# Product groups of 64 patches, a second GELU that writes pixel by pixel, and conv1 in one piece behind conv2

## The chip, the cores and the metric

The kernel runs on one core of a Trainium2 chip. It is one program written by hand for five engines: PE (TensorE, matmuls), DVE (VectorE), ACT (ScalarE), POOL (GpSimd) and SP (SyncE, which issues most DMAs). Engines run side by side and wait for each other by semaphores only. The metric is the device time of the whole program in microseconds (us).

## What is computed

Sixteen images of 3 x 112 x 112 are cut into 7 x 7 patches of 16 x 16 pixels, 784 patches in all. Each patch goes through a small convolution net, becomes a token of 192 numbers, and the 784 tokens go through attention and a mixture of experts. Cut to what the change touches, with `x` the normalised patches (784, 3, 16, 16):

```python
x = _conv2d(x, conv1_w, conv1_b)              # 3 -> 64 channels, 3x3
residual = x
x = gelu(_group_norm(x, gn1_g, gn1_b))        # 32 groups of 2 channels
x = _conv2d(x, rconv1_w, rconv1_b)            # 64 -> 64, 3x3
x = gelu(_group_norm(x, gn2_g, gn2_b))
x = _conv2d(x, rconv2_w, rconv2_b)            # 64 -> 64, 3x3
x = residual + x
x = _conv2d(x, proj_w, proj_b, stride=16)     # the whole patch -> 192 numbers
tokens = x.reshape(16, 49, 192) + row_emb + col_emb
```

Behind it stand two rounds of attention with layer norms, and the experts; the change touches only how the tokens are handed to them.

## The kernel before, and what sets its order

The third convolution and the projection are both linear, so the kernel folds them ahead of time into one matrix `wc` (64 channels x 256 pixels by 192), and does the same with conv1 for the residual. What is left for each patch is: conv1, norm, gelu1, conv2 (the reference's `rconv1`), norm, gelu2, and a product of gelu2's 64 x 256 values with `wc`. Float32 values are split into two float16 parts, a high and a low one.

**Slots.** The patches are worked on in 98 slots of 8 (`OCTS`; two halves of the partitions, each with 4 patches, `QN`). `slots` (L201) writes the order of each engine: slots 0 to 10 written out, then a loop of 6 turns with 14 slots each, then 95 to 97 written out. In slot n:

- PE (`pe_step`, L447): conv2 of slot n in two parts. `conv2(n, s, (0,))` are the terms with the high image (18 rounds of four matmuls of 64 x 64 weights, L419, the first nine with the high weights and the second nine with the low), then conv1 of slot n + 3 into its first bank (L399), then `conv2(n, s, (1,))`, the low image (9 rounds), then conv1 into its second bank. Then a seventh of a product group (L438 high by high and low weights, 384 columns; L442 low by high, 192 columns), or in slots 1 to 7 the residual for one block of tokens (L387). Ahead of the last pair of the product PE waits, for the next slot, for high1's image and for gelu2, which has to have read the banks that conv2 writes next (`images`, L403).
- DVE (`dve_step`, L803): `coefs` (L785 to L789) turns the variances of the last slot into the scale and shift `gn`; at some slots `take` (L800) adds a finished product group into the tokens `res`; then `stats1` for conv1's first bank (L742, two instructions), `stats2` for conv2's banks (L749, four), `stats1` for the second bank (L742, two); then `front` (L756 to L778), a chain of small steps that ends in the variances `vv`. L756 has two SBUF inputs of 128 x 16.
- POOL (`pool_step`, L858): `power` (L843), variance to the power -1/2; then, when `gn` is there, `low1` (L849), the low part of gelu1 for conv2's image, and `low2` (L855), the low part of gelu2 for the product.
- ACT (`act_step`, L594): `gelu1` of slot n + 2 (L566, four instructions), `gelu2` of slot n - 1 (L576, four), `high1` (L584) and `high2` (L591), the high parts.
- SP (`sp_step`, L292): `load_im` (L259), the patches for conv1, when conv1's second bank of two slots on is done; then `swap` (L289), four DMAs that bring gelu2's values from `g2r` (channels and patches) to `g2s` (channels of one half of the pixels on each half of the partitions), when low2 has freed `g2s`.

Norm coefficients of both GELUs are made in one chain: `gn` made in slot n serves gelu1 of slot n + 2 and gelu2 of slot n - 1.

**Product groups.** `HG` = 56 patches make a group, 7 slots (`GO`), 14 groups (`NHG`). A group has 64 pairs of pixels; a pair is two pixels side by side in two column halves of PE, at 56 of 64 columns. `QP` deals the 64 pairs to seven slots, 10 or 9 each. The groups' sums stand in one PSUM bank, `accp`; `take` moves them to `res` (56 partitions of each half, 7 blocks). The last groups run behind the slots. The tower then reads `res` through two DMAs (L954) into `h_tok`, 112 tokens in each of 7 blocks.

**Layouts.** gelu2 writes `g2r[channel, patch, pixel]`, 256 neighbouring floats in each instruction. high2 and low2 read `g2s[channel, s, patch, pixel]` with the patch innermost, floats 128 apart, and write `g2_h` and `g2_l` with 56 patches innermost.

## Time and profile before

| | us |
|---|---|
| median of 3 runs (lowest, highest) | 1573.35 (1570.19, 1576.75) |
| the profiled execution | 1577.12 |
| its span, first to last instruction | 1575.3 |
| busy: PE / DVE / ACT / POOL | 1400.4 / 926.5 / 890.9 / 661.2 |
| mean granted TensorE clock | 0.942 |
| 240 to 1122 us (the slots): busy PE / DVE / ACT / POOL | 856.9 / 541.0 / 628.5 / 612.2 of 882 |

All times in the rows below are from this one profiled execution. A row of the timeline has the start, the time until the end of the last of its instructions, the engine, the line and what it writes and reads; "x4" means four instructions merged, and the brackets say how long the engine had been idle and for whom. Two instructions of one engine can overlap, so the distance between starts says more than the duration. The clock 1.00 is 2.4 GHz.

### The profile page before, as it was taken

How to read it: one execution, taken by the hardware profiler on the slowest of the kernel's cores; microseconds unless marked ns; L12 is line 12 of the kernel's file. 1: busy time of each engine (PE TensorE's matmuls, PEld its weight loads, DVE VectorE, ACT ScalarE, POOL GpSimd, SP SyncE). 2: the span in 40 equal slices, each digit the busy share in tenths (PEclk: the TensorE clock that was granted, in tenths of full speed). 3: DMA queues.
4: the chain of work that ended last, by engine and by line, in shares of the span. 5: the costliest groups of instructions: out<-in, count | busy, mean ns of one | idle time of the engine just before them, and what ended most of it. 6: DMA issues, size and time to landing. Idle time of an engine off the chain costs nothing. (4 is left out here: it accounts for less than half of the span.)

```text
span 1575.3 us, 52152 instructions
## 1 busy us (share of the span) xinstructions
PE 1400.4 (89%) x21051; PEld 870.6 (55%) x21051; DVE 926.5 (59%) x2979; ACT 890.9 (57%) x1489; POOL 661.2 (42%) x311
## 2 busy tenths in 40 slices
PE   2899979999999989999999999999775487799996
PEld 1677745555555555555555555555454356566674
DVE  6555735666656655665665665566405636766764
ACT  5444436776767776776776776777512124435532
POOL 3000025777766776676776776776610000000000
PEclk9999979999999999999999999999887587799997
DMA  4747333444434443443443444344250010012100
GB/s 109 223 138 184 95 103 95 101 105 110 108 99 101 112 105 98 109 107 97 104 111 99 106 106 106 98 108 99 56 136 15 1 31 2 15 47 60 30 0 16
DMA packets 137907, 139.72 MB, mean 89 GB/s; under 512 B 13366, under 2 KB 120110, under 8 KB 137648
## 3 DMA queue, kind: packets, MB, share of 16 engines
q1 hardware_dynamic: 136976, 133.38, 32.8%
q8 instruction: 174, 2.85, 0.8%
q10 hardware_dynamic: 704, 3.05, 0.6%
q14 instruction: 53, 0.43, 0.1%
HBM read 75.44 MB, written 10.48 MB: 55 GB/s over the span
## 5 line engine op out<-in xcount | busy, mean ns | idle before, releaser
L419 PE MATMUL bank<-imgs,r_h 64*64 64x450 f16 (+2 forms) x7056 | 409.9, 374 | 20.5 <-issue 17.4
L566 ACT ACTIVATE g<-bank,gn 128x256 f32<-128x256 f32 x392 | 189.0, 563 | 244.6 <-DVE gn L789 244.6
L843 POOL TENSOR_TENSOR vv<-vv,expo 128x8 f32<-128x8 f32 x101 | 165.2, 1636 | 380.9 <-DVE vv L776 380.9
L419 PEld LDWEIGHTS bank<-imgs,r_h 64*64 64x64 f16 x7056 | 193.4, 108 | 191.5 <-issue 68.2
L855 POOL TENSOR_TENSOR mid<-g2s,mid 128x1024 f16<-128x1024 f32 x98 | 263.9, 2693 | 6.5 <-ACT mid L591 5.0
L438 PE MATMUL bank<-big,mid 128*56 128x384 f16 x1792 | 233.7, 328 | 14.3 <-POOL mid L855 10.8
L849 POOL TENSOR_TENSOR imgs<-g,imgs 128x1024 f16<-128x1024 f32 x98 | 209.0, 2133 | 84.6 <-DVE gn L789 84.6
L442 PE MATMUL bank<-big,mid 128*56 128x192 f16 x1792 | 221.8, 247 | 0.0
L419 PE MATMUL bank<-imgs,r_l 64*64 64x480 f16 (+2 forms) x3528 | 202.2, 370 | 0.0
L591 ACT ACTIVATE mid<-g2s 128x1024 f16<-128x1024 f32 x98 | 198.2, 2022 | 2.7 <-DMA g2s<-g2r 2.7
L576 ACT ACTIVATE g2r<-bank,gn 128x256 f32<-128x256 f32 x392 | 190.1, 582 | 14.5 <-DMA g2s<-g2r 14.3
L749 DVE BATCH_NORM_STATS2 stat<-bank 128x6 f32<-128x256 f32 x392 | 139.3, 418 | 90.5 <-PE bank L419 90.5
L1226 POOL TENSOR_TENSOR ln_r<-ln_r,expo 112x7 f32<-112x7 f32 x4 | 5.9, 1479 | 395.1 <-DVE ln_r L1248 395.1
L742 DVE BATCH_NORM_STATS2 stat<-bank 128x6 f32<-128x256 f32 x392 | 147.5, 418 | 38.1 <-PE bank L399 37.6
L419 PEld LDWEIGHTS bank<-imgs,r_l 64*64 64x64 f16 x3528 | 107.3, 108 | 79.4 <-issue 2.9
L349 PE MATMUL bank<-imgs,mid 64*64 64x480 f16 (+3 forms) x2592 | 139.4, 370 | 0.0
L438 PEld LDWEIGHTS bank<-big,mid 128*56 128x56 f16 x1792 | 100.3, 107 | 68.7 <-issue 16.9
L785 DVE TENSOR_TENSOR gn<-vv,gamma 128x8 f32<-128x8 f32 x101 | 16.9, 167 | 186.5 <-POOL vv L843 170.1
L349 PEld LDWEIGHTS bank<-imgs,mid 64*64 64x64 f16 x2592 | 105.5, 108 | 31.4 <-issue 0.8
L584 ACT ACTIVATE imgs<-g 128x1024 f16<-128x1024 f32 x98 | 106.5, 1087 | 12.5 <-PE bank L419 12.5
L1102 PE MATMUL bank<-q_T,w1s 96*128 96x392 f16 x576 | 101.0, 333 | 8.4 <-DVE w2s L1327 6.7
L442 PEld LDWEIGHTS bank<-big,mid 128*56 128x56 f16 x1792 | 100.0, 107 | 8.6
(184 smaller groups left out, 1723.7 us busy)
## 6 DMA issues: line engine op xcount, KB each, us to landing
g2s<-g2r SPq DMA_DIRECT2D x392, 128.0 KB, 2.5
im<-x_dram SPq DMA_DIRECT2D x294, 134.7 KB
g<-in_proj SPq DMA_DIRECT2D x48, 256.0 KB, 4.4
w<-in_w SPq DMA_DIRECT2D x16, 576.0 KB, 5.3
z_dram<-g2s SPq DMA_DIRECT2D x96, 54.0 KB
mid<-z_dram SPq DMA_DIRECT2D x6, 864.0 KB, 10.3
x_dram<-big ACTq DMA_DIRECT2D x2, 1488.4 KB, 10.8
big<-in_x SPq DMA_DIRECT2D x3, 784.0 KB, 7.5
```

The lines of the kernel that those rows point to most:

```text
L349: mm = pe.matmul(o[:, :, lo:hi, xl:xh], w[CH * r:CH * r + CH, t, :], img(s, part)[CH * r:CH * r + CH, :, 8 * h + lo + dy - 1:8 * h + hi + ...
L419: mm = pe.matmul(o[:, :, lo:hi, xl:xh], w[CH * r:CH * r + CH, t, :], img(s, part)[CH * r:CH * r + CH, 2 * h:2 * h + 2, lo + dy - 1:hi + dy ...
L438: pe.matmul(accp[at, 0:2 * E], g2_h[s][:, q, :], wc[:, q, :, :], start=(i == 0), stop=(i == HALF // 2 - 1), skip_group_check=True)
L442: mm = pe.matmul(accp[at, 0:E], g2_l[s][:, q, :], wc[:, q, 0, :], start=False, stop=(i == HALF // 2 - 1), skip_group_check=True)
L566: op = act.activation(g1[s][:, k, :], c1p[s][k // 2][:, (k % 2) * PIX:(k % 2) * PIX + PIX], ACT.Gelu, bias=gn[s][:, 1, 0, k:k + 1], scale= ...
L576: op = act.activation(g2r[:, k, :], cab[s][k // 2][:, (k % 2) * PIX:(k % 2) * PIX + PIX], ACT.Gelu, bias=gn[1 - s][:, 1, 1, k:k + 1], scal ...
L591: act.activation(g2_h[gs][:, :, at:at + NBAT], g2s[:, s].rearrange("p n q -> p q n"), ACT.Copy)\
L742: op = dve.bn_stats(st[k][:, 0, 2 * q + n, :], c1p[k][q][:, n * PIX:n * PIX + PIX])
L749: op = dve.bn_stats(st[k][:, 1, m, :], cab[1 - k][m // 2][:, (m % 2) * PIX:(m % 2) * PIX + PIX])
L843: pool.tensor_tensor(vv[:, 2], vv[:, 1], expo[:, 0:2 * QN].rearrange("p (l n) -> p l n", l=2), ALU.pow)\
L849: pool.tensor_tensor(img(s, 1).rearrange("p n r q -> p (n r q)"), g1[s][:, :, :].rearrange("p n q -> p (n q)"), img(s, 0).rearrange("p n r ...
L855: pool.tensor_tensor(g2_l[gs][:, :, at:at + NBAT], g2s[:, s].rearrange("p n q -> p q n"), g2_h[gs][:, :, at:at + NBAT], ALU.subtract).then ...
```

## The change

Four things, in one diff.

1. `HG` becomes 64: 12 groups of 8 slots and a thirteenth of 16 patches (2 slots). Every slot does 8 pairs of a 64-patch group. The thirteenth has its own product behind the slots (`last_product`), four pixels side by side in four column strips of 32, and its own take of 8 steps one behind the other. The loop becomes 4 turns of 16 slots, with 19 slots written out ahead of it and 15 behind it. The residual is made for blocks of 64 and one of 16, and `res` now holds 128 tokens in a block, so the handoff to the tower takes 13 DMAs, 7 on SP and 6 on ACT.
2. gelu2 writes `g2r[channel, pixel, patch]`: each of its four instructions writes one float in every four. `g2s` has the four patches of a half innermost, so high2 and low2 read four neighbouring floats at a time. A swap DMA moves one run of 512 floats in each partition where it moved four of 128.
3. conv2 is no longer cut: all 27 rounds, then both banks of conv1. The wait for low1's image stands ahead of conv2.
4. DVE does stats2 first, then both pairs of stats1.

```diff
-HG = GT // 2
-NHG = TOK // HG
+HG = CH
+NHG = -(-TOK // HG)
...
-        g2r = sb("g2r", [128, QN, PIX])
-        g2s = sb("g2s", [128, 2, NBAT, HALF])
+        g2r = sb("g2r", [128, PIX, QN])
+        g2s = sb("g2s", [128, 2, 2, HALF, QN])
...
-            for u in range(11):
+            for u in range(19):
                 step(0, u)
-            with eng.Fori(0, 6) as i:
-                for j in range(14):
-                    step(i, 11 + j)
-            for u in range(95, OCTS):
+            with eng.Fori(0, 4) as i:
+                for j in range(2 * GO):
+                    step(i, 19 + j)
+            for u in range(19 + 8 * GO, OCTS):
                 step(0, u)
...
-                        sp.dma_start(g2s[CH * h:CH * h + CH, s, QN * top:QN * top + QN, :],
-                                     g2r[CH * top:CH * top + CH, :, HALF * h:HALF * h + HALF]).then_inc(p_sw, 16)
+                        sp.dma_start(g2s[CH * h:CH * h + CH, s, top],
+                                     g2r[CH * top:CH * top + CH, HALF * h:HALF * h + HALF, :]).then_inc(p_sw, 16)
...
                 pe.wait_ge(p_h1, n + 1)
                 need(pe, p_g2, n - 1)
-
-            def conv2(n, s, parts):
+                pe.wait_ge(p_img, n + 1)
+
+            def conv2(n, s):
...
+            def last_product():
+
+                nt = TOK - (NHG - 1) * HG
+                pe.wait_ge(p_l2, OCTS)
+                pe.wait_ge(p_take, (NHG - 1) * 4)
+                for q0 in range(0, HALF, 4):
+                    for j in range(4):
+                        pe.matmul(accp[32 * j:32 * j + nt, 0:2 * E], g2_h[0][:, q0 + j, 0:nt], wc[:, q0 + j, :, :],
+                                  start=(q0 == 0), stop=(q0 == HALF - 4), skip_group_check=True)
+                    for j in range(4):
+                        mm = pe.matmul(accp[32 * j:32 * j + nt, 0:E], g2_l[0][:, q0 + j, 0:nt], wc[:, q0 + j, 0, :],
+                                       start=False, stop=(q0 == HALF - 4), skip_group_check=True)
+                mm.then_inc(p_acc, 1)
...
-                conv2(n, s, (0,))
+                conv2(n, s)
                 c = (u - 3) % GO
-                pairs = list(range(QP[c], QP[c + 1]))
+                pairs = list(range(GO * c, GO * c + GO))
...
-                pe.wait_ge(p_img, n + 1)
                 if later:
-                    conv1(n + AHEAD, (u + AHEAD) % 2, 0, i * 7 + ((u + AHEAD) // 2 + 1))
-                conv2(n, s, (1,))
-                if later:
+                    conv1(n + AHEAD, (u + AHEAD) % 2, 0, i * GO + ((u + AHEAD) // 2 + 1))
                     conv1(n + AHEAD, (u + AHEAD) % 2, 1, 0)
...
-            product(NHG - 2, 0, list(range(QP[4], QP[7])))
-            product(NHG - 1, 1, list(range(HALF // 2)))
+            product(NHG - 3, 0, list(range(HALF // 2 - GO, HALF // 2)))
+            product(NHG - 2, 1, list(range(HALF // 2)))
+            last_product()
...
-                    op = act.activation(g2r[:, k, :], cab[s][k // 2][:, (k % 2) * PIX:(k % 2) * PIX + PIX], ACT.Gelu,
+                    op = act.activation(g2r[:, :, k], cab[s][k // 2][:, (k % 2) * PIX:(k % 2) * PIX + PIX], ACT.Gelu,
...
-                act.activation(g2_h[gs][:, :, at:at + NBAT], g2s[:, s].rearrange("p n q -> p q n"), ACT.Copy)\
+                act.activation(g2_h[gs][:, :, at:at + NBAT].rearrange("p q (t n) -> p q t n", n=QN),
+                               g2s[:, s].rearrange("p t q n -> p q t n"), ACT.Copy)\
...
+            def last_take():
+                nt = TOK - (NHG - 1) * HG
+                dve.wait_ge(p_acc, NHG)
+                for n in range(8):
+                    j, m = n % 4, n // 4
+                    dve.wait_ge(p_take, (NHG - 1) * 4 + n)
+                    dve.scalar_tensor_tensor(res[0:nt, NG - 1, :], accp[32 * j:32 * j + nt, m * E:m * E + E], 1.0 / (S * S),
+                                             res[0:nt, NG - 1, :], ALU.mult, ALU.add).then_inc(p_take, 1)
...
-                if u + AHEAD < OCTS:
-                    stats1(n + AHEAD, k, 0)
                 if 0 <= u < OCTS:
                     op = stats2(n, k)
                 if u + AHEAD < OCTS:
+                    stats1(n + AHEAD, k, 0)
                     op = stats1(n + AHEAD, k, 1)
...
+        cuts = sorted(set(range(0, TOK, GT)) | set(range(0, TOK, 128))) + [TOK]
+        PIECES = [(h_tok[t % GT:t % GT + e - t, t // GT, :], res[t % 128:t % 128 + e - t, t // 128, :])
+                  for t, e in zip(cuts, cuts[1:])]
...
-            for s in range(2):
-                sp.dma_start(h_tok[HG * s:HG * s + HG, :, :], res[CH * s:CH * s + HG, :, :]).then_inc(t_in, 16)
+            for dst, src in PIECES[0::2]:
+                sp.dma_start(dst, src).then_inc(t_in, 16)
...
+            for dst, src in PIECES[1::2]:
+                act.dma_start(dst, src).then_inc(t_in, 16)
```

PE, slot 10, written out ahead of the loop, before (`im_1` is conv1's input, `r_h` conv2's high weights, `big` holds `wc`, `mid` gelu2's parts). The middle of the slot:

```order
L419 MATMUL bank<-imgs,r_l 64x2x15x15 x4
L399 MATMUL bank<-im_1,c_w 64x512 x2
L419 MATMUL bank<-imgs,r_h 64x512 x4
L419 MATMUL bank<-imgs,r_h 64x2x15x15 x4
L419 MATMUL bank<-imgs,r_h 64x2x240 x4
L419 MATMUL bank<-imgs,r_h 64x2x15x15 x4
L419 MATMUL bank<-imgs,r_h 64x32x15 x8
L419 MATMUL bank<-imgs,r_h 64x2x15x15 x4
L419 MATMUL bank<-imgs,r_h 64x2x240 x4
L419 MATMUL bank<-imgs,r_h 64x2x15x15 x4
L399 MATMUL bank<-im_1,c_w 64x512 x2
L438 MATMUL bank<-big,mid 56x384 x2
```

The same stretch now, in a slot that has a product (the first is slot 11):

```order
L420 MATMUL bank<-imgs,r_h 64x2x240 x4
L420 MATMUL bank<-imgs,r_h 64x2x15x15 x4
L401 MATMUL bank<-im_1,c_w 64x512 x4
L436 MATMUL bank<-big,mid 64x384 x2
L440 MATMUL bank<-big,mid 64x192 x2
```

The conv1 pair that stood between conv2's second and third nine rounds has moved behind the third, and the product's pairs use 64 columns.

DVE, a slot with a residual block (its copy is the second row), before, from the coefficients to the first step of `front`:

```order
L789 TENSOR_TENSOR gn<-beta,vv 128x8
L735 COPY res<-bank 56x192 x2
L742 BN_STATS stat<-bank 128x6 x2
L749 BN_STATS stat<-bank 128x6 x4
L742 BN_STATS stat<-bank 128x6 x2
L756 TENSOR_TENSOR rr<-stat,sbias 128x2x8
```

And now:

```order
L802 TENSOR_TENSOR gn<-beta,vv 128x8
L749 COPY res<-bank 64x192 x2
L762 BN_STATS stat<-bank 128x6 x4
L755 BN_STATS stat<-bank 128x6 x4
L769 TENSOR_TENSOR rr<-stat,sbias 128x2x8
```

The two instructions of conv1's first bank (L742 before, L755 now) stood ahead of conv2's four and now stand behind them, directly ahead of `front`.

## Rows read from the trace of the kernel before

**Rows 1.** Timeline of POOL: start us, duration us, engine, line, output<-input [idle, for whom].

```profile
607.39 2.13 POOL L849 TENSOR_TENSOR imgs<-g,imgs 128x1024 f16<-128x1024 f32 x1 [0.79 <-DVE gn L789]
...
613.88 1.64 POOL L843 TENSOR_TENSOR vv<-vv,expo 128x8 f32<-128x8 f32 x1 [1.71 <-DVE vv L776]
616.30 2.13 POOL L849 TENSOR_TENSOR imgs<-g,imgs 128x1024 f16<-128x1024 f32 x1 [0.79 <-DVE gn L789]
618.40 2.68 POOL L855 TENSOR_TENSOR mid<-g2s,mid 128x1024 f16<-128x1024 f32 x1
```

**Rows 2.** Timeline of DVE, the same slot.

```profile
618.28 1.43 DVE L749 BATCH_NORM_STATS2 stat<-bank 128x6 f32<-128x256 f32 x4 [1.24 <-PE bank L419]
619.63 0.75 DVE L742 BATCH_NORM_STATS2 stat<-bank 128x6 f32<-128x256 f32 x2
620.40 0.71 DVE L756 TENSOR_TENSOR rr<-stat,sbias 128x16 f32<-128x16 f32 x1
```

**Rows 3.** Timeline, a slot with residual: DVE and POOL.

```profile
271.11 0.17 DVE L756 TENSOR_TENSOR rr<-stat,sbias 128x16 f32<-128x16 f32 x1
...
272.96 1.64 POOL L843 TENSOR_TENSOR vv<-vv,expo 128x8 f32<-128x8 f32 x1 [2.04 <-DVE vv L776]
```

**Rows 4.** Timeline of PE, a slot just behind a loop edge.

```profile
611.98 2.06 PE L419 MATMUL bank<-imgs,r_h 64*64 64x512 f16 x36
...
615.84 0.41 PE L399 MATMUL bank<-im,c_w 81*64 81x512 f16 x2
616.17 2.06 PE L419 MATMUL bank<-imgs,r_h 64*64 64x512 f16 x36
618.16 0.41 PE L399 MATMUL bank<-im,c_w 81*64 81x512 f16 x2
618.40 0.33 PE L438 MATMUL bank<-big,mid 128*56 128x384 f16 x2
...
620.71 1.65 PE L419 MATMUL bank<-imgs,r_h 64*64 64x512 f16 x28
```

**Rows 5.** Timeline, a later slot: POOL and PE.

```profile
696.89 2.13 POOL L849 TENSOR_TENSOR imgs<-g,imgs 128x1024 f16<-128x1024 f32 x1 [0.79 <-DVE gn L789]
...
700.74 0.35 PE L438 MATMUL bank<-big,mid 128*56 128x384 f16 x2 [0.15 <-ACT g2r L576]
...
701.10 2.06 PE L419 MATMUL bank<-imgs,r_h 64*64 64x512 f16 x36
```

**Rows 6.** Instructions of ACT by line: count, busy us, mean ns, idle; two stretches.

```profile
L591 ACT ACTIVATE mid<-g2s 128x1024 f16<-128x1024 f32 x88 | 178.2, 2025 | 0.0
L576 ACT ACTIVATE g2r<-bank,gn 128x256 f32<-128x256 f32 x348 | 168.8, 584 | 1.3 <-DMA g2s<-g2r 1.1
...
L584 ACT ACTIVATE imgs<-g 128x1024 f16<-128x1024 f32 x87 | 94.7, 1088 | 8.4 <-PE bank L419 8.4
...
L508 ACT ACTIVATE mid<-bank 128x112 f32<-128x112 f32 x42 | 8.7, 417 | 0.0
...
L548 ACT ACTIVATE mid<-bank 128x96 f32<-128x96 f32 x12 | 2.3, 253 | 0.2 <-PE bank L373 0.2
```

**Rows 7.** Timeline of POOL across a loop edge.

```profile
705.82 2.13 POOL L849 TENSOR_TENSOR imgs<-g,imgs 128x1024 f16<-128x1024 f32 x1 [0.79 <-DVE gn L789]
...
727.81 2.13 POOL L849 TENSOR_TENSOR imgs<-g,imgs 128x1024 f16<-128x1024 f32 x1 [0.76 <-DVE gn L789]
```

**Rows 8.** Timeline behind the slots, and by line one PE group of the tower.

```profile
1127.80 2.70 POOL L855 TENSOR_TENSOR mid<-g2s,mid 128x1024 f16<-128x1024 f32 x1 [0.79 <-DVE gn L789]
...
1140.87 0.53 PE L438 MATMUL bank<-big,mid 128*56 128x384 f16 x2 [10.77 <-POOL mid L855]
...
1158.35 1.53 DVE L800 SCALAR_TENSOR_TENSOR res<-bank,res 56x192 f32<-56x192 f32 x4 [26.69 <-PE bank L442]
1160.17 1.73 SPq L954 DMA_DIRECT2D h_tok<-res  x2
...
L1063 PE MATMUL bank<-prob_T,v2b 49*32 49x49 f32 x384 | 7.5, 239 | 1.0 <-ACT ctx_T L1186 1.0
```

61 lines of the change are left out of this document (32 added, 29 removed).

## The prediction

> **What bounds the kernel now.** I read the table above first. The 98 slots of the convolution loop, 240 to 1122 us, are more than half of the span; there PE is busy 856.9 of 882 us, 97%. That looks like a kernel bound by PE, but busy time can't tell "never waits" from "waits 0.2 us a slot". So I read the timeline of single slots, engine by engine, and looked for the closed chains that set the distance from one slot to the next.
>
> First chain, POOL with DVE. Low1 (L849) starts every 8.91 us, at 607.39 and 616.30 [rows 1]. From its start: low2 (L855) begins after 2.10 and runs 2.68, until 621.08. DVE's first small step, L756, starts at 620.40 but takes 0.71 and ends at 621.11, 0.03 behind low2 [rows 2]. Where low2 is already over, the same step takes 0.17 [rows 3]. So it is held until low2 ends. From its end to `power` (L843) are 1.68 (271.28 to 272.96) [rows 3], power takes 1.64, and from its end to the next low1 are 0.78 [rows 1]. Sum 2.10 + 2.68 + 0.03 + 1.68 + 1.64 + 0.78 = 8.91. This chain closes on itself and is exactly the slot.
>
> Second chain, PE alone. From conv2's start at 611.98 to the next at 620.71 are 8.73 with 9 pairs [rows 4], 8.77 for the mean of 9.14 pairs. That slot lies where PE catches up after a loop edge and waits for nobody. Later PE waits a little for gelu2 [rows 5].
>
> Third chain, through two slots: conv2 ends, statistics, coefficients, gelu1 and gelu2 on ACT, then the conv2 that needs the bank gelu2 read. It is shorter now, and it is the one that the change lengthens.
>
> **The chains after the change.** I take the start of low1, P, as the mark of the coefficients.
>
> PE: from conv2's start to its end are 6.18 (611.98 to 618.16). Its 27 rounds of four matmuls are cut by conv1's first bank: 18 rounds and a switch take 3.86 (to 615.84), conv1 0.33, 9 rounds and a switch 1.99 (616.17 to 618.16) [rows 4]. 9 rounds are then 1.87 and a switch 0.12; 27 rounds with one switch 5.73. Then both conv1 banks, 0.24 + 0.21, and the product: 9 pairs take 2.31 now (618.40 to 620.71), some 0.245 each and 0.11 for the switch; 8 take 2.07. Sum 8.25. PE alone gains 0.52 a slot against 8.77. This is what the change offers, and only that much if nobody else holds the slot.
>
> POOL with DVE: 6.23 + low2. Low2 now reads g2s at steps of one pixel row; after the change it reads four neighbouring floats. Its low bound is low1, the same 1024 elements read in order: 2.13 [rows 1]. Its high bound is no change, 2.68. I take 2.13 to 2.35, nearer low1, since what sets the two apart is the order of the reads. The chain then takes 8.36 to 8.58.
>
> Conv2 to gelu2: statistics start 0.12 behind conv2's end (618.16 to 618.28), take 1.35 until the next group, and that pair takes 0.77 until L756 [rows 2, 4]. The change moves conv1's first pair from ahead of stats2 to behind it: another 0.77. So 3.01 instead of 2.24. From L756 to P are, free of low2, 1.85 + 1.64 + 0.78 = 4.27 [rows 1, 3]. P to the next conv2 where PE waits for gelu2: 696.89 to 701.10, 4.21 [rows 5]. Round once through two slots: 5.73 + 3.01 + 4.27 + 4.21 = 17.22, so 8.61 a slot, plus half of what gelu2 loses by its new writes. Before the change the same sum is 6.18 + 2.24 + 4.27 + 4.21 = 16.90, 8.45 a slot: hidden under 8.91. It becomes the bound.
>
> **Gelu2's writes.** It stops writing 256 neighbouring floats and writes one float every 16 bytes. The nearest row is L508, ACT copying 112 columns to floats 28 bytes apart: 417 ns. L548 copies 96 in order in 253, and from L548 to L584 (1088 for 1024) a column costs 0.90, so 112 in order would take 267; the steps cost 150 ns, 1.34 ns each. But 42 such copies keep ACT busy only 8.7 us, 0.207 apart, 1.85 ns a column, which for 256 columns is 0.474; gelu2's four stand 0.485 apart already (168.8 over 348) [rows 6]. So I expect no loss between them, and the last one to end 256 x 1.34 = 0.34 later. Low bound 0. High bound: each element pays what a stepped read pays in high2 against high1, (2025 - 1088) / 1024 = 0.92 ns, on all 1024: 0.94 [rows 6]. I take 0.34, the row of stepped writes itself. The slot is 8.61 + 0.17 = 8.78, or 0.13 less than now.
> On this the Trainium skill, page "SBUF — State Buffer", section "Door 1: The DMA port swizzle", speaks against the change: SBUF has lines of 16 bytes, and each access that goes to a new line pays. By this rule high2 and low2 gain and each of gelu2's 1024 writes pays; the page gives no price, so it is a rival of its own below. On the read side the trace agrees: high2 takes 2025 ns where high1 takes 1088 [rows 6].
>
> High2's gain (about 0.9, to high1's length) lies on ACT, which waits for the coefficients in every slot, so it is worth nothing in the loop. The swap DMAs carry the same bytes in longer pieces and end before gelu2 wants them; nothing. Three waits are moved. PE's wait for low1's image now stands ahead of conv2; low1 ends at P + 2.13, the next conv2 starts at P + 4.21 [rows 1, 5]. SP's load of the next patches waits for conv1's second bank, whose place is kept; the swaps queued behind that load stay where they are. Conv1's second bank wants two of the four gelu1, which start at P; two take some 0.485 + 0.58 = 1.07, by gelu2's row [rows 6]. By the sums above P stands 13.01 - 8.78 = 4.23 behind conv2's start, so conv2 ends at P + 1.50 and the second bank comes at P + 1.74: 0.6 of cover. If it went, the product and the next conv2 would wait behind it.
>
> **The rest of the sum.**
> Slots: some 90 x 0.13 = 11.7 us less. The seven slots with residual in place of a product are bound by PE and lose the switch and its wait, 0.2 each: 1.4 less.
> Loop edges: two slots across one take 727.81 - 705.82 = 21.99 instead of 17.84 [rows 7]; the five edges of the run give 22.19 on average, so 4.35 each. Six turns of 14 become four of 16, five edges become three: 8.7 less.
> Tail: now the last group waits for the last low2 and runs from 1140.87 on, its takes end at 1159.88 (1158.35 + 1.53). After: group 12 starts when slot 95's low2 is done, 1130.50 now and about 1 earlier then. From a group's first pair to its takes are 17.5 (1140.87 to 1158.35), of which 64 pairs at 0.245 are 15.7 and the rest is mostly slow first pairs (0.53 long, where 0.33 is usual) [rows 4, 8]; the takes and the wait for them cost 1.6. Then the new last group: 128 pixels in 32 rounds of four, if four column tiles of 32 run side by side as two of 64 do, 32 x 0.245 = 7.8. L1063 shows four such tiles: 384 matmuls of 49 float columns in 7.5 us [rows 8]. Eight takes one behind the other, 8 x 0.38, and 0.3 ahead of them. End at 1129.5 + 17.5 + 1.6 + 7.8 + 3.4 = 1159.8: no change. What is new on the path is paid by the idle 11 us ahead of 1140.87.
> Handoff: the tokens go to the tower in 13 DMAs, 7 of them on SP and 6 on ACT, instead of 2 on SP, and nothing starts before they land. Two issues took 1.73 [rows 8]. The bytes are the same, so the low bound is 0; if each of seven costs 0.87 to issue, 4.3 more. I take 1.5, nearer to none, since the pieces are small.
>
> Together -11.7 - 1.4 - 8.7 + 0 + 1.5 = -20.3 us. The profiled run took 1577.12 (its span 1575.3 and 1.8 around it), 3.8 above the median of 1573.35; against its own time 1556.8, against the median 1553.0.
>
> **Rivals.**
> *Gelu2's steps are free and low2 falls under 2.4.* Slot 8.61, 90 x 0.30 = 27 instead of 11.7: -35.6, 1537.7. For it: gelu2's pace already hides the line rate. Against: L508's longer end.
> *Low2 keeps its 2.68*, because its pattern gets one more dimension and its length is not the reads' order. Then the first chain stands as it is, 8.91; conv2 and product gain on PE for nothing. Only the edges and the handoff are left, with the residual slots: -8.7 - 1.4 + 1.5 = -8.6, 1564.8. For it: POOL's other numbers are all for long runs, no row has runs of four.
> *Slower: gelu2 pays per element.* Place: the four L576 in ACT's queue ahead of PE's bank wait. At 0.94 the slot is 8.61 + 0.47 = 9.08, 0.17 more than now: +15.3 - 10.1 + 1.5 = +6.7, 1580.1, and 1582.9 with the handoff at its high bound. It eats the whole slot gain from a loss of 0.60 on. For it: the read side shows just this price. Against: L508's pace of 0.207. The Trainium skill's rule of 16-byte lines (page "SBUF — State Buffer", as above) speaks for it.
> *The last group runs two by two or one by one*: +7.8 or +23.5 on top of the forecast, 1560.8 or 1576.5. Against: L1063.
> That the change doesn't do what it says I leave at nothing: the order above shows conv1 and the pairs where the diff puts them.
>
> **Numbers.** Forecast, 1546 to 1561: 0.43. Steps free: 0.19. Low2 unchanged, or a middle loss in gelu2, 1561 to 1570: 0.20. Gelu2 per element: 0.12. Last group in twos or ones: 0.06. A measurement of this kernel can tell about 0.5%, 7.9 us. Faster by more: 0.43 + 0.19 and a fifth of the middle case, 0.66. Within: the rest of the middle case and a third of the last two, 0.23. Slower: 0.11. The range reaches to the free steps and over the middle case, and stops short of gelu2's worst: 1538 to 1574.
>
> **What would show it.** Low1 every 8.78 instead of 8.91, and in it: low2 at 2.13 to 2.35, high2 near 1.1, L756's successor short and no longer ending with low2, P to conv2 at 4.5, the four gelu2 still 0.485 apart with only the last longer. PE waiting for gelu2 in each slot. Three edges. Rounds of four at 0.245 in the last group. It would be wrong if gelu2's spacing grew, if low2 stayed at 2.7, or if conv1's second bank waited for gelu1.

## The result and the profile after

| | before | after |
|---|---|---|
| median us (all runs of the first comparison) | 1572.79 (1570.19 to 1576.75, 4 runs) | 1562.06 (1558.46 to 1562.96, 4 runs) |
| the same, second comparison | 1572.93 (17 runs) | 1563.07 (1557.45 to 1567.54, 6 runs) |
| profiled execution, its span | 1577.12, 1575.3 | 1558.46, 1556.7 |
| distance of low1 in an ordinary slot, mean (median) | 8.95 (8.92) | 8.86 (8.88); second profile 8.90 (8.89) |
| two slots across a loop edge, mean | 22.19, five edges | 23.05, three edges |

The ratio after to before is 0.992 (0.9893 to 0.9947), in the second comparison 0.9933 (0.9909 to 0.9958). The change takes about 10 us, half of the 20.3 that were forecast. The brackets behind a ratio are its 95% interval. "An ordinary slot" is one with a product and without a loop edge; the count starts with the tenth slot. The recorded expectations below call a slot an octet.

Rows of the page (its fifth part) of the kernel after, for gelu2 (L588, was L576), high2 (L603, was L591) and low2 (L877, was L855); they answer to [rows 6] and to low2 in [rows 1]:

```profile
L588 ACT ACTIVATE g2r<-bank,gn 128x256 f32<-128x256 f32 x392 | 249.9, 819 | 12.4 <-DMA g2s<-g2r 8.6
...
L877 POOL TENSOR_TENSOR mid<-g2s,mid 128x1024 f16<-128x1024 f32 x98 | 209.8, 2141 | 6.6 <-ACT mid L603 5.0
...
L603 ACT ACTIVATE mid<-g2s 128x1024 f16<-128x1024 f32 x98 | 105.9, 1081 | 4.8 <-DMA g2s<-g2r 4.8
```

Low2 is at the low end of its forecast, 2141 ns instead of 2693; high2 is at high1's length. But gelu2 went from 584 ns to 819, all four in each slot, not only the last.

The timeline of POOL, two slots (columns as in [rows 1]; L871 is low1, L865 power):

```profile
601.92 2.13 POOL L871 TENSOR_TENSOR imgs<-g,imgs 128x1024 f16<-128x1024 f32 x1 [0.79 <-DVE gn L802]
...
607.86 1.64 POOL L865 TENSOR_TENSOR vv<-vv,expo 128x8 f32<-128x8 f32 x1 [1.71 <-DVE vv L789]
610.28 2.14 POOL L871 TENSOR_TENSOR imgs<-g,imgs 128x1024 f16<-128x1024 f32 x1 [0.79 <-DVE gn L802]
612.37 2.15 POOL L877 TENSOR_TENSOR mid<-g2s,mid 128x1024 f16<-128x1024 f32 x1
617.16 1.64 POOL L865 TENSOR_TENSOR vv<-vv,expo 128x8 f32<-128x8 f32 x1 [2.64 <-DVE vv L789]
619.59 2.14 POOL L871 TENSOR_TENSOR imgs<-g,imgs 128x1024 f16<-128x1024 f32 x1 [0.79 <-DVE gn L802]
```

Low1 comes after 8.36 and then after 9.31 us. The short slot is the POOL-DVE chain, 6.23 + 2.13, to the hundredth. The long one waits: power is idle for 2.64 us ahead of 617.16 instead of 1.71. The timeline of DVE shows why, in answer to [rows 2, 3] (L762 is stats2, L755 stats1, L769 the step that low2 holds back):

```profile
603.13 1.43 DVE L762 BATCH_NORM_STATS2 stat<-bank 128x6 f32<-128x256 f32 x4 [1.29 <-PE bank L420]
604.48 1.40 DVE L755 BATCH_NORM_STATS2 stat<-bank 128x6 f32<-128x256 f32 x4
605.91 0.27 DVE L769 TENSOR_TENSOR rr<-stat,sbias 128x16 f32<-128x16 f32 x1
...
612.53 1.42 DVE L762 BATCH_NORM_STATS2 stat<-bank 128x6 f32<-128x256 f32 x4 [0.75 <-PE bank L420]
613.87 1.40 DVE L755 BATCH_NORM_STATS2 stat<-bank 128x6 f32<-128x256 f32 x4
615.31 0.17 DVE L769 TENSOR_TENSOR rr<-stat,sbias 128x16 f32<-128x16 f32 x1
```

In the short slot L769 takes 0.27 and ends with low2 (606.18, and 604.01 + 2.13 = 606.14). In the long one it takes 0.17: low2 is long done, and DVE is late because conv2 was. The timeline of PE (L420 conv2, L401 conv1, L436 product), in answer to [rows 4, 5], and that of ACT (L578 gelu1, L588 gelu2, L596 high1):

```profile
606.32 0.35 PE L436 MATMUL bank<-big,mid 128*64 128x384 f16 x2 [0.97 <-issue]
...
606.68 2.06 PE L420 MATMUL bank<-imgs,r_h 64*64 64x512 f16 x36
...
612.40 0.62 PE L401 MATMUL bank<-im,c_w 81*64 81x512 f16 x4
...
615.07 2.06 PE L420 MATMUL bank<-imgs,r_h 64*64 64x512 f16 x36
```

```profile
601.88 1.93 ACT L578 ACTIVATE g<-bank,gn 128x256 f32<-128x256 f32 x4 [3.25 <-DVE gn L802]
603.68 2.54 ACT L588 ACTIVATE g2r<-bank,gn 128x256 f32<-128x256 f32 x4
605.96 1.11 ACT L596 ACTIVATE imgs<-g 128x1024 f16<-128x1024 f32 x1
```

The product's last pair stands behind PE's wait for gelu2 and starts 0.97 late. The trace puts this down to "issue", which is time for which it shows no releaser; but gelu2 ends at 606.22 (603.68 + 2.54) and the pair starts 0.10 later. Four gelu2 now take 2.54; at 584 ns and 0.456 apart they took 1.94. Added loss 0.60, where 0.34 was taken and 0.94 was the high bound. From low1's start to conv2: 606.68 - 601.92 = 4.76, and 4.79 in the next slot, against 4.21 [rows 5]. The closed chain through two slots (the ring of two slots, from here on) measures 5.72 (conv2) + 2.91 (statistics) + 4.28 + 4.78 = 17.69, or 8.85 a slot. So this ring is the bound, as forecast, and 0.07 above the forecast 8.78.

From the waits of the ordinary stretch 300:1080 (waiting engine and line, releaser, us, times, longest):

```profile
engine line waited for: us in total, times, longest us
...
PEld bank L401 <- ACT g L578: 14.5, 37, 0.6
```

Conv1's second bank does wait for gelu1, in 37 slots. Since PE is idle for gelu2 later in the same slot, this is not what ends last there.

**Where the time went.** The second profiles of both kernels lie near their medians (spans 1571.6 and 1560.7, 10.9 apart). First low1: 218.32 and 214.23, -4.1. From there to the third: 18.6 and 20.5, +1.9, with the granted clock of the kernel after at 0.93 in 213:236. Third to last: 871.4 and 862.6, -8.8. Behind it: +0.1. The first pair of profiles is 18.6 apart: -5.1, -3.1, -13.7 and, behind the last low1, +3.2. Its -3.1 is no merit of the change: in that profile of before the granted clock in 218:236 is 0.81 (1.00 in the second one), and the way from first to third low1 takes 21.9. Its +3.2 lies in the tower and is not in the second pair.

Third to last differs between the two pairs for a like reason. The second profile of after has one slot of 11.85, 3.0 longer than an ordinary one, with the granted clock at 0.57 in 319:327; the first has none such. Without this slot its ordinary slots are 8.87 apart, as in the first profile (8.86). So slots, edges and the slots with residual give some 13 us together where the clock stays up, and the stretch ahead of the slots 4 to 5; the medians differ by 10. Stretches of low clock, which come in one execution and not in the other, make up part of the difference; two profiles of each kernel can't tell how often they come, and the sum is not closed here.

The tail, in answer to [rows 8] (L452 the new last product, L813 and L822 takes, L1176 the copies of the tokens, L1182 the tower's first):

```profile
1108.14 0.53 PE L436 MATMUL bank<-big,mid 128*64 128x384 f16 x2 [3.92 <-POOL mid L877]
...
1127.12 0.34 PE L452 MATMUL bank<-big,mid 128*16 128x384 f16 x4 [1.72 <-DVE res L813]
...
1127.36 0.34 PE L452 MATMUL bank<-big,mid 128*16 128x384 f16 x4
```

```profile
1125.44 1.53 DVE L813 SCALAR_TENSOR_TENSOR res<-bank,res 64x192 f32<-64x192 f32 x4 [18.13 <-PE bank L440]
1135.18 3.05 DVE L822 SCALAR_TENSOR_TENSOR res<-bank,res 16x192 f32<-16x192 f32 x8 [8.21 <-PE bank L455]
```

```profile
1138.53 4.10 ACTq L1176 DMA_DIRECT2D h_tok<-res  x6
1145.06 0.72 ACT L1182 ACTIVATE x_T<-bank 96x224 f32<-96x224 f32 x2 [29.91 <-PE bank L1013]
```

Group 11 starts 1108.14, its takes begin 17.3 later (17.5 forecast), rounds of four come every 0.24 (0.245 forecast), eight takes last 3.05. From the last low1 to the end of the takes: 47.85 before, 48.05 after (1138.23 - 1090.18). The forecast of no change held. The handoff (from the end of the takes to L1182, L1153 before) went from 6.31 to 6.83 us: +0.5 where 1.5 was taken.

### The profile page after: what moved, and what is told of

It is laid out like the page before. It is cut to its first block and busy times, and to the rows that moved or that the text cites. A ratio compares the mean times of both kernels' runs of the same rounds, so it can differ in the third digit from the quotient of the medians.

```text
span 1556.7 us, 51159 instructions
## 1 busy us (share of the span) xinstructions
PE 1354.8 (87%) x20779; PEld 857.1 (55%) x20779; DVE 859.8 (55%) x2978; ACT 848.8 (55%) x1489; POOL 607.2 (39%) x311
## 2 busy tenths in 40 slices
DMA packets 63483, 139.53 MB, mean 90 GB/s; under 512 B 13532, under 2 KB 20723, under 8 KB 63237
## 3 DMA queue, kind: packets, MB, share of 16 engines
q8 instruction: 164, 2.69, 0.8%
## 5 line engine op out<-in xcount | busy, mean ns | idle before, releaser
L420 PE MATMUL bank<-imgs,r_h 64*64 64x450 f16 (+2 forms) x7056 | 407.5, 373 | 17.5 <-issue 12.7
L578 ACT ACTIVATE g<-bank,gn 128x256 f32<-128x256 f32 x392 | 189.1, 563 | 275.6 <-DVE gn L802 275.6
L865 POOL TENSOR_TENSOR vv<-vv,expo 128x8 f32<-128x8 f32 x101 | 165.2, 1636 | 412.5 <-DVE vv L789 412.5
L420 PEld LDWEIGHTS bank<-imgs,r_h 64*64 64x64 f16 x7056 | 202.9, 108 | 183.4 <-issue 45.0
L588 ACT ACTIVATE g2r<-bank,gn 128x256 f32<-128x256 f32 x392 | 249.9, 819 | 12.4 <-DMA g2s<-g2r 8.6
L436 PE MATMUL bank<-big,mid 128*64 128x384 f16 x1536 | 206.0, 329 | 41.8 <-issue 34.1
L871 POOL TENSOR_TENSOR imgs<-g,imgs 128x1024 f16<-128x1024 f32 x98 | 209.1, 2134 | 83.3 <-DVE gn L802 83.3
L762 DVE BATCH_NORM_STATS2 stat<-bank 128x6 f32<-128x256 f32 x392 | 139.5, 418 | 175.6 <-PE bank L420 175.4
L877 POOL TENSOR_TENSOR mid<-g2s,mid 128x1024 f16<-128x1024 f32 x98 | 209.8, 2141 | 6.6 <-ACT mid L603 5.0
L420 PE MATMUL bank<-imgs,r_l 64*64 64x480 f16 (+2 forms) x3528 | 199.7, 368 | 0.0
L440 PE MATMUL bank<-big,mid 128*64 128x192 f16 x1536 | 191.3, 246 | 0.0
L420 PEld LDWEIGHTS bank<-imgs,r_l 64*64 64x64 f16 x3528 | 105.0, 107 | 78.5 <-issue 0.7
L436 PEld LDWEIGHTS bank<-big,mid 128*64 128x64 f16 x1536 | 88.5, 110 | 104.2 <-issue 55.7
L755 DVE BATCH_NORM_STATS2 stat<-bank 128x6 f32<-128x256 f32 x392 | 137.8, 411 | 3.1 <-PE bank L401 3.1
L798 DVE TENSOR_TENSOR gn<-vv,gamma 128x8 f32<-128x8 f32 x101 | 16.9, 167 | 184.3 <-POOL vv L865 175.2
L596 ACT ACTIVATE imgs<-g 128x1024 f16<-128x1024 f32 x98 | 107.7, 1099 | 7.4 <-PE bank L420 7.3
L603 ACT ACTIVATE mid<-g2s 128x1024 f16<-128x1024 f32 x98 | 105.9, 1081 | 4.8 <-DMA g2s<-g2r 4.8
L1232 ACT ACTIVATE v2b<-v 128x392 f16<-128x392 f32 x96 | 49.9, 529 | 84.9 <-DVE h_tok L1379 84.9
```

What stands on the lines that cost most here:

```text
L420: mm = pe.matmul(o[:, :, lo:hi, xl:xh], w[CH * r:CH * r + CH, t, :], img(s, part)[CH * r:CH * r + CH, 2 * h:2 * h + 2, lo + dy - 1:hi + dy ...
L436: pe.matmul(accp[at, 0:2 * E], g2_h[s][:, q, :], wc[:, q, :, :], start=(i == 0), stop=(i == HALF // 2 - 1), skip_group_check=True)
L440: mm = pe.matmul(accp[at, 0:E], g2_l[s][:, q, :], wc[:, q, 0, :], start=False, stop=(i == HALF // 2 - 1), skip_group_check=True)
L578: op = act.activation(g1[s][:, k, :], c1p[s][k // 2][:, (k % 2) * PIX:(k % 2) * PIX + PIX], ACT.Gelu, bias=gn[s][:, 1, 0, k:k + 1], scale= ...
L588: op = act.activation(g2r[:, :, k], cab[s][k // 2][:, (k % 2) * PIX:(k % 2) * PIX + PIX], ACT.Gelu, bias=gn[1 - s][:, 1, 1, k:k + 1], scal ...
L596: act.activation(img(s, 0).rearrange("p n r q -> p (n r q)"), g1[s][:, :, :].rearrange("p n q -> p (n q)"), ACT.Copy).then_inc(p_h1, 1)
```

## The experiments

**The kernel before and the one after again**, for slots, edges and their scatter between profiles. No edit.

> The kernel before once more, to see what moves between two executions of the same program. The profile of the changed kernel is 18.6 us shorter in span than that of the one before, but the medians differ by 10.7; in the profiles 8 us of the 18.6 lie ahead of slot 0, where the change does nothing. If those 8 us are a matter of the execution, this profile has its third low1 a few us earlier than 240.07, and its slots stand 8.95 apart as before, with five edges of 22.2 for two slots.

> The changed kernel once more, timed in more rounds: 10 to 12 us faster than the kernel before, and slots 8.86 apart as in its first profile. If the first profile was lucky ahead of the slots, the third low1 now starts later than 231.93.

Slots 8.95 and 8.90, edges 21.98 and 23.35 for two slots. The third low1 came at 236.95 in the kernel before, 3.1 earlier, and at 234.75 in the one after, 2.8 later than in its first profile: so these 3 us are a matter of the execution, and the 4 to 5 us by which the first low1 is earlier are not.

**The parts of the change one by one.** First the old layout in the kernel after:

```diff
-        g2r = sb("g2r", [128, PIX, QN])
-        g2s = sb("g2s", [128, 2, 2, HALF, QN])
+        g2r = sb("g2r", [128, QN, PIX])
+        g2s = sb("g2s", [128, 2, NBAT, HALF])
...
-                    op = act.activation(g2r[:, :, k], cab[s][k // 2][:, ...], ACT.Gelu,
+                    op = act.activation(g2r[:, k, :], cab[s][k // 2][:, ...], ACT.Gelu,
```

> The changed kernel with the second GELU's old layout: it writes neighbouring floats again, and high2 and low2 read floats 128 apart. Theory (three chains, the slot is the longest): gelu2 loses its 0.60 us, so the two-slot chain falls to 8.53, but low2 is back at 2.68 and the chain of POOL and DVE is back at 8.91; slots 8.95 apart instead of 8.86, 8 us slower than the changed kernel, some 1570. Rival (gelu2's slow writes are what ate the gain, and nothing else): the slots fall to 8.55 and the kernel is 27 us faster than the changed one.

Measured 1570.5, 0.9978 (0.9959 to 0.9998). Rows by line of ACT and of POOL, ordinary stretch:

```profile
L603 ACT ACTIVATE mid<-g2s 128x1024 f16<-128x1024 f32 x86 | 174.8, 2032 | 0.0
L588 ACT ACTIVATE g2r<-bank,gn 128x256 f32<-128x256 f32 x340 | 165.3, 585 | 0.9 <-DMA g2s<-g2r 0.4
```

```profile
L876 POOL TENSOR_TENSOR mid<-g2s,mid 128x1024 f16<-128x1024 f32 x85 | 229.9, 2705 | 0.0
```

The old durations are back, all three, and the slots at 8.94 (median; mean 9.00, 8.95 expected) sit on the POOL-DVE chain, 6.23 + 2.70. The layout is the part that frees the slots. The rival, that it only costs, fell.

**Conv2 cut again by conv1's first bank**, in the kernel after, with DVE's old order:

```diff
-                conv2(n, s)
+                conv2(n, s, (0,))
...
                 if later:
                     conv1(n + AHEAD, (u + AHEAD) % 2, 0, ...)
+                conv2(n, s, (1,))
+                if later:
                     conv1(n + AHEAD, (u + AHEAD) % 2, 1, 0)
```

> The changed kernel with conv2 cut again by conv1's first bank, and DVE's old order: stats1 of the first bank, stats2, stats1 of the second. Theory: the two-slot chain loses 0.77 of statistics behind conv2 and gets back 0.45 of PE's work ahead of its end, 0.32 for two slots; slots 8.70 instead of 8.86, 14 us faster than the changed kernel, some 1548. Rival (PE's own work sets the slot, so each switch counts): 0.2 to 0.45 a slot more, 18 to 40 us slower than the changed kernel.

Measured 1557.89, 0.9908 (0.9882 to 0.9933): 5 us better than the change itself where 14 were expected, a difference that the two intervals don't separate. The slots speak more clearly: median 8.77 against 8.89, mean 8.82 against 8.86 and 8.90, where 8.70 was expected. The ring without the third and fourth part of the change is (16.90 + 0.60) / 2 = 8.75. Against that stand the slots with residual, 9.26 as in the kernel before (9.02 after), 1.3 us from the third low1 to the tenth slot. So the conv1 move with DVE's new order, made to shorten PE's own chain, lengthens the one that binds, by 0.12 us a slot by the median. The two parts were not tried apart.

**The layout alone, and the conv1 move alone**, on the kernel before. The edits are those of the change's diff; the loop stays that of the kernel before, six turns of 14 slots with five edges.

> The kernel before with the new pixel-by-pixel layout of gelu2's output and of the swapped copy, and nothing else: groups stay at 56, conv1 and DVE's order stay as before, the five iterations of seven octets stay. Theory: all three rings are shorter than 8.95 us. GpSimd and VectorE: 6.23 + 2.13 = 8.36; TensorE alone 8.77; the ring of two slots 8.45 plus half of gelu2's loss of 0.60, 8.75. So TensorE's own 8.77 bounds, slots come every 8.8 us, some 0.15 x 90 = 13 us less, the five edges stay as dear as they are: about 1560 us. Rival: TensorE's stretches are what an octet costs already in the kernel before, and VectorE and GpSimd only follow it: slots stay at 8.95 and the time stays at 1573.

> The kernel before with conv1's second bank moved directly behind the first and VectorE's two steps changed over with it, and nothing else. Theory: low2 stays at 2.7 us, so the ring of GpSimd and VectorE stays at 8.9 and holds the slots at 8.95; the ring of two slots (17.22 without gelu2's loss) is under it at 8.6. The time stays within 5 us of the kernel before, 1573. Rival, if the step costs by itself (conv1's second bank waits for gelu1 with all of TensorE's queue behind it, 0.3 us a slot or more): 25 us slower, 1598. Second rival, if TensorE's order was the bound before: 10 to 20 us faster.

The move alone: 1575.97, 1.002 (1.0004 to 1.0035), slots 8.91 as before. That theory held: with low2 at 2.69 the POOL-DVE chain rules, and shortening PE brings nothing. The layout alone: 1567.12, 0.9954 (0.9929 to 0.998). Its slots came as computed, 8.77 by the median, but of the 13 us only 6 arrived. From third to last low1 it takes 871.8, the kernel before 871.4: what the slots give, the five edges take back. (The profiled run, 1572.44, is 5 us above the median of its seven, so the median run got back part of this.) Two slots across an edge measure 24.2 instead of 22.0. The windows of the first edge, kernel before and layout alone (from:to, length, busy us of PE, PEld, DVE, ACT and POOL, granted clock, DMA's share and GB/s):

```profile
448.00:452.00 4.00, 0.59 (x8) 0.22 (x8) 1.95 (x11) 2.33 (x2) 2.29 (x2) 0.86 0.35 80
452.00:456.00 4.00, 4.00 (x60) 2.30 (x56) 0.50 (x3) 1.17 (x3) 1.12 (x1) 0.71 0.53 130
```

```profile
448.00:452.00 4.00, 1.69 (x20) 0.94 (x24) 0.50 (x3) 0.17 (x1) 1.74 (x2) 0.64 0.44 101
452.00:456.00 4.00, 4.00 (x48) 2.05 (x44) 0.00 (x0) 4.00 (x8) 4.00 (x2) 0.51 0.31 100
```

PE's timeline in the same two places, conv2 behind the edge:

```profile
451.61 3.37 PE L419 MATMUL bank<-imgs,r_h 64*64 64x512 f16 x36 [3.41 <-issue]
```

```profile
450.31 3.90 PE L419 MATMUL bank<-imgs,r_h 64*64 64x512 f16 x36 [3.56 <-issue]
453.96 3.02 PE L419 MATMUL bank<-imgs,r_l 64*64 64x512 f16 x36
```

At the edge PE is idle for 3.4 and 3.6 us (<-issue), and then runs slower: the first 36 matmuls of conv2 take 3.37 and 3.90 instead of 2.06, the next 36 take 2.04 and 3.02 instead of 2.04. In 452:456 the granted clock is 0.71 and 0.51 of full speed; 0.5 is the 1.2 GHz level. So an edge is two costs, a stop and a slow restart, and the second differs from edge to edge: in the two profiles of the kernel before the first 36 take 2.88 to 3.74 and the next 36 take 2.04 to 3.12. The layout alone has 3.89 or 3.90 and then 2.95 to 3.14 at all five edges: its clock stays low about twice as long (the mean granted clock over 448:456 is 0.57, against 0.79). From conv2's start to its third 36 are 6.9 us there and 5.5 to 6.0 in the kernel before, which is half of the 2.2. Why its restart is always the dear one, and where the other half goes, is open.

One edge shows the stop without the restart, the third in the kernel after with conv2 cut again:

```profile
826.86 2.06 PE L421 MATMUL bank<-imgs,r_h 64*64 64x512 f16 x36 [3.49 <-issue]
```

PE stops for 3.49 us, the granted clock stays at 1.00 in 822:834, the first 36 take their 2.06, and the two slots take 21.2 instead of the 22.8 and 23.0 of that kernel's other edges.

**Conv1's first bank earlier still**, at the end of the product and ahead of conv2:

```diff
+            def first_bank(i, u):
+                if 10 <= u and u + 1 + AHEAD < OCTS:
+                    conv1(i * 2 * GO + u + 1 + AHEAD, (u + 1 + AHEAD) % 2, 0, ...)
...
                     product(i * 2 + ahead, ahead % 2, pairs[-1:])
+                    first_bank(i, u)
```

> The changed kernel, but conv1's first bank of the following octet stands at the end of the product's batch, ahead of conv2, instead of behind it, and VectorE takes stats1 ahead of stats2 as in the kernel before. Theory: the ring of two slots loses the stretch in which conv2 stands between the swap and gelu1's next input: (5.73 + 2.24 + 4.27 + 4.21 + 0.60) / 2 = 8.5 us, below it GpSimd and VectorE at 8.36. Octets come every 8.55 us instead of 8.88, some 90 x 0.33 = 30 us less: about 1533. Rival, if TensorE's stretches and its queue are the bound in the changed kernel: no change from 1563. Second rival: conv2 comes later in every octet since the bank stands ahead of it, gelu2 with it, and the time is 1575 or more.

Measured 1551.64, 0.9861 (0.9838 to 0.9885), slots 8.78 (median 8.70) instead of 8.52. Faster than the change by 11 us, a third of what was expected. Its timeline, once round the ring of two slots (L585 gelu1, L769 stats2):

```profile
608.89 1.93 ACT L585 ACTIVATE g<-bank,gn 128x256 f32<-128x256 f32 x4 [2.54 <-DVE gn L809]
...
613.60 0.41 PE L401 MATMUL bank<-im,c_w 81*64 81x512 f16 x2
613.94 2.06 PE L420 MATMUL bank<-imgs,r_h 64*64 64x512 f16 x36
...
619.78 1.42 DVE L769 BATCH_NORM_STATS2 stat<-bank 128x6 f32<-128x256 f32 x4 [1.47 <-PE bank L420]
...
626.40 1.02 ACT L585 ACTIVATE g<-bank,gn 128x256 f32<-128x256 f32 x2 [2.63 <-DVE gn L809]
```

Gelu1 to conv2 to stats2 to gelu1 is 17.51 us here, 8.76 a slot, where 17.05 was reckoned. Conv2 starts 5.05 behind gelu1 where the sum has 4.81: conv1's first bank (613.60) now stands between PE's wait for gelu2 and conv2, and the sum left it out. With 0.24 for it the ring is 17.29, 8.65 a slot. Another 0.27 of this turn is a pause of DVE between the first two steps of `coefs` (625.53 and 626.00). The stretch from `front` to low1 is longer than 4.4 us in 26 of this kernel's last 87 slots and in 23 and 25 of the kernel after, but in 4 to 14 of the written-out kernels below; what it is, no run tells. A wait that the kernel after doesn't have also shows (waits of 200:1090):

```profile
PE bank L401 <- DMA im<-x_dram: 8.6, 19, 1.0
```

The bank stands so early that it meets the load of its own patches.

**No loop edges**: all 98 slots written out.

```diff
-            for u in range(19):
-                step(0, u)
-            with eng.Fori(0, 4) as i:
-                for j in range(2 * GO):
-                    step(i, 19 + j)
-            for u in range(19 + 8 * GO, OCTS):
+            for u in range(OCTS):
                 step(0, u)
```

> The changed kernel with all 98 octets written out, so that no loop edge is left. Theory: each of the three edges costs 5.4 us over two ordinary slots, so 16 us go: about 1547. Rival, if what an edge costs is the loading of instructions that have not run yet, which a program three times as long pays everywhere: no gain or a loss, 1563 or more, and slots that vary.

Measured 1540.6, 0.9797 (0.9775 to 0.9818). 22 us less than the change, where 16 were expected: from third to last low1 841.4 instead of 862.6, of which three edges are 3 x 5.5 = 16.6; most of the rest is the one slot of 11.85 in the second profile of after. Against its first profile the stretch is 16.9 shorter. The ordinary slots are as they were, 8.85. From the tenth slot on no two slots together take over 19 us any more, so the rival fell.

**Both together.**

> Both edits on the changed kernel: conv1's first bank of the following octet at the end of the product's batch ahead of conv2, and all 98 octets written out. Theory: they act in different places (inside an octet, and at the three edges), so their gains over the changed kernel add up: 11 us (1563 to 1552) and 22 us (1563 to 1541), together 33 us: about 1530. Rival: what the written-out program gains is itself in part a shorter ring inside the octets, so the two overlap and the time is 1537 or more.

Measured 1543.7, 0.9792 (0.9765 to 0.9819): no better than without the bank ahead. The rival's time came, by another cause than it named. The median slot did fall, 8.67 against 8.83, but PE waits for the patches again and more (200:1090):

```profile
PEld bank L396 <- DMA im<-x_dram: 21.1, 30, 1.8
```

One stretch of two slots takes 20.7, and the way from first to third low1 21.8 instead of 18.8, with the granted clock at 0.83 in 215:235 (1.00 in the run without the bank ahead). The second is not this edit's doing: the first profile of before and that of the last kernel below have the same 21.8 to 21.9 with the clock at 0.81 and 0.83.

**Conv2 cut and no loop.**

> The changed kernel with conv2 cut by conv1's first bank again (conv1 and VectorE's order as in the kernel before) and all 98 octets written out. Theory: what conv1's move costs is paid inside every octet (8.816 with the cut against 8.904 us without, 5 us in all), and the loop edges are paid apart from it (22 us), so both gains add: 1563 - 5 - 22 = 1536. Rival: without edges TensorE's queue is full in either order and the move makes no difference, 1541; or the written-out program again meets late loads of images, as with the bank ahead, 1544 or more.

Measured 1537.92, 0.976 (0.9738 to 0.9783), slots 8.77 by the median: 1536 was expected, and both gains add up.

**The price of gelu2's writes.** The layout in pairs of patches: gelu2 writes every 8 bytes, low2 and high2 read two values in a row.

```diff
-        g2r = sb("g2r", [128, PIX, QN])
-        g2s = sb("g2s", [128, 2, 2, HALF, QN])
+        g2r = sb("g2r", [128, 2, PIX, 2])
+        g2s = sb("g2s", [128, 2, 2, 2, HALF, 2])
...
-                    op = act.activation(g2r[:, :, k], cab[s][k // 2][:, ...], ACT.Gelu,
+                    op = act.activation(g2r[:, k // 2, :, k % 2], cab[s][k // 2][:, ...], ACT.Gelu,
...
-                act.activation(g2_h[gs][:, :, at:at + NBAT].rearrange("p q (t n) -> p q t n", n=QN),
-                               g2s[:, s].rearrange("p t q n -> p q t n"), ACT.Copy)\
+                act.activation(g2_h[gs][:, :, at:at + NBAT].rearrange("p q (m n) -> p q m n", n=2),
+                               g2s[:, s].rearrange("p t m q n -> p q (t m) n"), ACT.Copy)\
```

> The changed kernel, but gelu2's output and the swapped copy are laid out in pairs of patches, so that gelu2 writes a value every 8 bytes instead of every 16, and high2 and low2 read two values in a row instead of four. Theory 1, gelu2's price is what the distance of its writes costs (0.585 us at 4 bytes, 0.82 at 16): at 8 bytes it lies between, near 0.66, and four of them take 2.05 us instead of 2.54, which takes 0.25 us from each octet's ring of two slots; low2 lies between 2.14 and 2.70 for the same reason, near 2.3, and then the ring of GpSimd and VectorE is at 8.5 and holds nothing back. Slots 8.70 instead of 8.88: about 1550. Theory 2, any write that isn't next to the one before costs the same: gelu2 stays at 0.82 us and low2 rises: 1563 to 1568. Theory 3, the reads of two values cost as much as those of one (low2 2.7, high2 2.0): GpSimd and VectorE bound at 8.9 and the time is 1566.

Measured 1540.13, 0.9781 (0.9754 to 0.9808), 23 us less than the change. Rows by line, ordinary stretch, and one slot's four gelu2 in the timeline:

```profile
L588 ACT ACTIVATE g2r<-bank,gn 128x256 f32<-128x256 f32 x352 | 174.0, 602 | 5.1 <-DMA g2s<-g2r 4.9
...
L603 ACT ACTIVATE mid<-g2s 128x1024 f16<-128x1024 f32 x89 | 102.1, 1147 | 0.0
```

```profile
L877 POOL TENSOR_TENSOR mid<-g2s,mid 128x1024 f16<-128x1024 f32 x89 | 192.0, 2157 | 0.8 <-DVE gn L802 0.8
```

```profile
613.80 1.98 ACT L588 ACTIVATE g2r<-bank,gn 128x256 f32<-128x256 f32 x4
```

Gelu2 takes 602 ns, four of them 1.98: the loss is 0.04, not the 0.11 of theory 1, and low2 stays at 2157, high2 at 1147. Theories 2 and 3 fell, and theory 1 asked too much for the writes and the reads alike (1550). The ring forecast for the change, 8.61 plus half the loss, gives 8.63 here; the slots measure 8.63 (mean). One number, 0.60 against 0.04, makes 19 to 22 us: 82 x (8.86 or 8.90, less 8.63).

**The best of both**: pairs, conv2 cut, no loop.

> The changed kernel with three edits: gelu2's output in pairs of patches, conv2 cut by conv1's first bank again, and all 98 octets written out. Theory, by the rings: with the cut, the ring of two slots is (16.90 + 0.08) / 2 = 8.49 us, where 0.08 is what four gelu2 with writes 8 bytes apart have cost over plain ones; GpSimd and VectorE 6.23 + 2.16 = 8.39; so octets come every 8.5 us, against 8.63 in the pair layout alone and 8.79 in the written-out kernel with the cut. 88 x (8.79 - 8.50) = 26 us less than that kernel's 1538: about 1512. Rival: TensorE's stretches of the cut order, which lie at 8.77 us in the kernel before with groups of 56, hold the octets at 8.7 or more: 1530 or more.

Measured 1516.5 (1509.51 to 1523.77), 0.9645 (0.962 to 0.9669): 56 us faster than the kernel before and some 46 faster than the change. POOL's timeline (L872 low1, L878 low2, L866 power):

```profile
612.24 2.13 POOL L872 TENSOR_TENSOR imgs<-g,imgs 128x1024 f16<-128x1024 f32 x1 [0.79 <-DVE gn L802]
614.33 2.16 POOL L878 TENSOR_TENSOR mid<-g2s,mid 128x1024 f16<-128x1024 f32 x1
618.21 1.64 POOL L866 TENSOR_TENSOR vv<-vv,expo 128x8 f32<-128x8 f32 x1 [1.72 <-DVE vv L789]
620.63 2.14 POOL L872 TENSOR_TENSOR imgs<-g,imgs 128x1024 f16<-128x1024 f32 x1 [0.78 <-DVE gn L802]
```

Its slots are 8.55 (median 8.49), against 8.49 computed; low1 to low1 here 8.39, the POOL-DVE chain 6.23 + 2.16. The rival put PE's stretches at 8.7 or more and fell with that number. But PE alone in the cut order with 8 pairs is 8.77 - 1.14 x 0.245 = 8.49, the very slot, and PE waits only 6.5 us in all in 300:1040, some 86 slots. So here PE and the ring of two slots stand level, and this run can't tell which of them binds.

**The rings beside all the slots.** A ring computed from single rows, and the median slot of each kernel:

| kernel | POOL-DVE | two slots / 2 | PE alone | measured |
|---|---|---|---|---|
| before | 8.91 | 8.45 | 8.77 | 8.92 |
| conv1 move alone | 8.92 | 8.61 | 8.53 | 8.91 |
| layout alone | 8.36 | 8.75 | 8.77 | 8.77 |
| after, old layout | 8.93 | 8.61 | 8.25 | 8.94 |
| after, conv2 cut | 8.36 | 8.75 | 8.49 | 8.77 |
| after | 8.37 | 8.91 (8.85 measured) | 8.25 | 8.88, 8.89 |
| after, bank ahead | 8.37 | 8.52 (8.76 measured) | 8.25 | 8.70 |
| after, in pairs | 8.39 | 8.63 | 8.25 | 8.57 |
| after, no loop | 8.37 | 8.91 | 8.25 | 8.83 |
| conv2 cut, no loop | 8.36 | 8.75 | 8.49 | 8.77 |
| bank ahead, no loop | 8.37 | 8.52 | 8.25 | 8.67 |
| best | 8.39 | 8.47 | 8.49 | 8.49 |

The largest of the three is within 0.08 us of the median slot in ten of twelve kernels. It failed for the two with the bank ahead, where the sum left out that bank and a DMA joined. In layout alone and in best, two columns lie within 0.02 of each other, so the table doesn't say which binds there.

## Why the prediction was right and wrong

The side, faster by over 0.5%, was as forecast. The time, 1562 to 1563 against a forecast of 1553.0, lies above the forecast's own bracket (1546 to 1561) and in the middle case (1561 to 1570, 0.20). The size was half.

That the side came out has luck in it. The handoff was 1 us cheaper than forecast, but 4 to 5 us come from ahead of the slots, where the prediction saw nothing; without them the 10 us would be 5 to 6, under the 7.9 us that it called the least it could tell.

**Held.** Low2 at 2.14 and high2 at 1.08. L769 short in the slots that low2 no longer holds. PE's wait for gelu2 in the slot. The two-slot ring as the new bound: the pair layout, which shortens nothing else of weight, brings the slots to the 8.63 of its sum. The slots with residual went from 9.26 to 9.02; but the slot ahead of them grew from 9.93 to 10.43, so from the third low1 to the tenth slot it is 0.9 us where 1.4 was said. The tail at +0.2, rounds at 0.24. Four column tiles side by side.

**The step that failed: gelu2's writes.** The prediction took the 0.207 us pace of L508's 42 copies for proof that steps cost nothing between instructions, and 0.34 for the last one alone. L588 shows the spacing grown as well: 2.54 for four is 0.82 + 3 x 0.573, where it was 0.456. The sum with 0.60 is 8.91, no gain at all in the slots; the real ring is 17.69 instead of 17.82, mostly in the statistics, 2.91 for 3.01. So the slots gave 7 us (82 x 0.09) where 11.7 stood. The prediction's own break-even was a loss of 0.60, and its middle case, 1561 to 1570, is what came. Two of its signs of being wrong showed: the spacing grew, and conv1's second bank waited for gelu1, though this cost nothing here.

The pace itself was read rightly; it was held against the wrong row. L508 keeps ACT busy without a pause (idle 0.0 in [rows 6]), so 0.20 apart is what such a copy costs. But the prediction compared its 1.85 ns a column with gelu2's own 1.89 and saw no loss. The row to compare it with is a copy of the same kind in order, from the trace of the kernel before:

```profile
30.70 7.91 ACT L508 ACTIVATE mid<-bank 128x112 f32<-128x112 f32 x38
...
187.43 0.39 ACT L548 ACTIVATE mid<-bank 128x96 f32<-128x96 f32 x2
```

The 38 copies with steps stand (7.91 - 0.42) / 37 = 0.20 apart for 112 columns; the two in order stand 0.39 - 0.25 = 0.14 apart for 96, so 0.16 for 112. By this estimate the steps cost 0.04 between copies, 0.09 for 256 columns, and four gelu2 would lose 0.34 + 3 x 0.09 = 0.61: the whole gain of the slots. It rests on one pair of copies and on scaling by columns, and its two parts differ from the measured 0.235 and 3 x 0.117; but the rows held the warning.

**Loop edges.** Forecast 8.7 for two edges fewer. The edges of the kernel after are dearer, 5.3 to 5.5 over two ordinary slots instead of 4.1 to 4.3, and three at that price against five at the old one give 4 to 5.5. The price of an edge was read as a constant; it holds a stop of PE and, at all edges but one of those measured, a clock that has to come back.

**Not seen: ahead of the slots.** The first low1 comes at 218.2 or 218.3 in the kernel before and 213.1 or 214.2 after. It is earlier in every kernel with groups of 64 and a loop (213.1 to 214.2 in six profiles of five kernels), not in the written-out ones (216.8 to 218.9), nor in those with groups of 56 (218.3, and 216.9 with the new layout). Part of it shows at the load of z, which is issued at 195.84 instead of 199.64. No run tells which of the groups' sizes, addresses or the program's length does it, so it is left open. It is 4 to 5 us.

**The handoff** cost 0.5 instead of 1.5.

**The rivals.** "Low2 keeps its 2.68" and "the steps are free" fall by one row each, L877 and L588. The slower rival had the price right and its effect wrong: each gelu2 does pay, (819 - 584) / 256 = 0.92 ns a value, the very number of high2's stepped read. But neighbours on ACT overlap: the distance between two grew by 0.117 only, so four lose 0.235 + 3 x 0.117 = 0.59 and not 0.94.

The Trainium skill's rule of 16-byte lines (page "SBUF — State Buffer", section "Door 1: The DMA port swizzle") has a half that the prediction left out: two accesses in a line are enough for full speed. The trace agrees: gelu2 is at 602 ns with two values in 16 bytes and at 819 to 823 with one. The page's own example of what is free, a step of four float values, does not hold for these writes: that is the 16-byte step, and the measurement decides. The Trainium skill, page "GPSIMD Engine Reference", section "7. Performance pitfalls for Q7 kernels", has reads with an inner step over 8 bytes cost half as much again; here low2, with one of its two inputs read so, is 26% dearer (2693 ns against 2141).

## What to carry to other kernels

Between two layouts that trade a stepped write for a stepped read there may be a third: values in pairs, 8 bytes apart, left both sides at nearly full speed here, and the four values in a row that the change took were one step too far. Before a pace is called free, hold it against a row of the same kind without the steps. Compute each closed chain of the loop from single rows, before and after, with everything that the new order puts on it, and change only what stands on the longest; shortening PE by 0.5 us a slot was worth nothing while a longer ring stood, and putting conv1 behind conv2 lengthened the ring that had become the longest. A loop edge costs a stop and, nearly always, the clock behind it: count the edges, and look at the first matmuls behind each.

## What the runs showed of the hardware

- ACT writing 256 float values: 585 ns side by side, 602 ns 8 bytes apart, 819 to 823 ns 16 bytes apart. The price sets in between 8 and 16 bytes.
- ACT reading 1024 floats into fp16: 2025 ns one by one, 1147 in twos, 1082 in fours, 1088 in order. GpSimd subtracting, one operand read so: 2693, 2157, 2141, and 2134 in order.
- Across a loop edge PE issues nothing for 3.1 to 4.1 us. Behind it, at 37 of the 38 edges in ten profiles of eight kernels, the granted clock falls to its lower level (1.2 GHz) for about 3 us, or (at all edges of the layout alone and of the bank ahead, and at three others) for about 7; the first 36 matmuls of conv2 then take 2.7 to 3.9 us instead of 2.06. At the one edge without the fall they take 2.06 behind a stop of 3.49.
- A stop at an edge is not the only one that the clock falls behind: the written-out program has PE wait 2.69 us for gelu2 ahead of 311.44, the granted clock is 0.66 in 311:316, and the first 36 matmuls take 3.40. Otherwise its slots show no stop of PE over 2 us. The Trainium skill, page "Runtime: NRT & Kernel Launch", section "Instruction fetch mechanics", tells of a stall behind a taken branch; it gives no time for it, and no run here shows that the stop is this stall, only that it goes with the edges.
- The program's DMA packets went from 137,907 (before) to 63,483 (after) and 88,571 (pairs) for the same 139.5 to 139.7 MB, and no slot shows it.
